# First attention of a four-layer block: scores once, exponentials by rows of queries, then transposes

## The diff under test

The scores of a group are computed once. VectorE takes the row maxima of a bank and scales them; ScalarE computes the exponentials head by head with the maximum as a bias on each partition (eight instructions of 128 or 256 columns for a group in place of three of 512), into rows in SBUF. TensorE transposes the twelve 128x128 blocks of a group into banks 3 to 5, and ScalarE (two banks) and VectorE (one) copy them to where the values matmuls read. The scores have banks 0 to 2 alone. The groups of all batches form one run of 16 steps and two more: a step has the scores of its group, the transposes of the one before, the product with the values of the second before, and the division of the third before. Projections of batches 2 and 3 follow steps 3 and 7; all of batch 1 is projected ahead of step 0. A batch's sum, norm, logits and ranks come 6 to 9 steps after its first group, so those of the third batch fall into the two steps behind the last scores. The expert table of the first full tiles is computed at the end. The loads of expert 2's gate and up weights and of the second attention's output weights, and the scatters of slots on GpSimd, move as the diff shows. Cut to its core:

```diff
+        vaug3 = room(2 * KD * GU + 1024, 2 * HA * 32)
+        values_a = [vaug, vaug3, vaug2, vaug]
+
+        def rows_of(b):
+            o = 4 * HA * S // 2
+            two = room(2 * KD * GU, 1024) if b < B - 1 else R1[:, o:o + 1024]
+            return [two[:, 0:512], two[:, 512:1024], wob[:, :, :].rearrange("p k n -> p (k n)")]
...
-        AT = {0: named("at0", AN), 2: named("at2", AN + " values")}
+        AT = {0: named("at0", "placed scores maxima exps turned moved_s moved_v pv pv_e out_t divided all_t all_e projected added"), 2: named("at2", AN + " values")}
...
-            first = 3 * (g % 2) if l == 0 else 0 if shifted else 3
+            first = 0 if l == 0 or shifted else 3
...
-                if b == 0:
-                    nc.tensor.wait_ge(PA["evac_v"], 2 * len(BY_V) - len(LATE))
-                    nc.tensor.wait_ge(PA["evac_s"], 2 * len(BY_S))
+                nc.tensor.wait_ge(PA["evac_v"], min(b + 2, B) * len(BY_V))
+                nc.tensor.wait_ge(PA["evac_s"], min(b + 2, B) * len(BY_S))
...
-                elif i == 0 and g >= 2:
-                    nc.tensor.wait_ge(s["maxima"], b * 3 * G + 3 * (g - 1))
-                elif i == 0 and b > 0:
-                    nc.tensor.wait_ge(s["exps"], (b - 1) * 3 * G + 3 * (G - 1 + g))
+                else:
+                    later(nc.tensor, s["exps"], max(3 * (b * G + g - 1) + i + 1, 0))
...
-                nc.tensor.wait_ge(s["exps"], b * 3 * G + 3 * (g + 1))
+                nc.tensor.wait_ge(s["moved_s"], 2 * (b * G + g + 1))
+                nc.tensor.wait_ge(s["moved_v"], b * G + g + 1)
...
-        def attend_a_tensor(b):
-            max_tensor(0, b)
-            nc.tensor.wait_ge(AT[0]["max_e"], b + 1)
-            for g in range(GA):
-                if g < 2 and b < B - 1:
-                    items = [i for i in BY_V if i < ITEMS - 3 or g == 1]
-                    nc.tensor.wait_ge(PA["evac_v"], (b + 1) * len(BY_V) + len(items))
-                    nc.tensor.wait_ge(PA["evac_s"], (b + 2) * len(BY_S))
-                shifted_tensor(0, b, g)
-                if g == 0 and b > 0:
-                    norm_tensor(1, b - 1)
-                if g == 1 and b > 0:
-                    logits_tensor(1, b - 1)
-                if g == 2 and b > 0:
-                    rank_tensor(1, b - 1)
-                if g >= 1:
-                    pv_tensor(0, b, g - 1)
-                if g == 2 and b > 0:
-                    nc.tensor.wait_ge(FF[1]["slot"], b)
-                if g >= 2:
-                    out_t_tensor(0, b, g - 2)
...
+        RUN_A = B * GA
+
+        def turned_tensor(b, g):
+
+            s = AT[0]
+            n = b * GA + g
+            src = rows_of(b)
+            nc.tensor.wait_ge(s["exps"], 3 * n + 3)
+            if g == GA - 1 and b + 2 < B:
+                nc.tensor.wait_ge(PA["evac_v"], (b + 3) * len(BY_V))
+                nc.tensor.wait_ge(PA["evac_s"], (b + 3) * len(BY_S))
+            for i in range(2):
+                later(nc.tensor, s["moved_s"], max(2 * (n - 1) + i + 1, 0))
+                for j in range(2):
+                    c = 2 * i + j
+                    nc.tensor.transpose(BK[3 + i][:, j * S:j * S + P], src[0][:, c * P:(c + 1) * P], ident[:, :])
+                    last = nc.tensor.transpose(BK[3 + i][:, j * S + P:(j + 1) * S], src[1 + i][:, j * S:j * S + P], ident[:, :])
+                last.then_inc(s["turned"], 1)
+            later(nc.tensor, s["moved_v"], n)
+            for j in range(4):
+                o = (j % 2) * S + P
+                last = nc.tensor.transpose(BK[5][:, j * P:(j + 1) * P], src[1 + j // 2][:, o:o + P], ident[:, :])
+            last.then_inc(s["turned"], 1)
+
+        def of(n):
+            return n // GA, n % GA
+
+        def batch_at(n, behind):
+            b, g = of(n - behind)
+            return b if n >= behind and g == 0 and b < B - 1 else None
+
+        def attend_a_tensor():
+            for n in range(RUN_A + 2):
+                if n < RUN_A:
+                    scores_tensor(0, *of(n))
+                b = batch_at(n, 7)
+                if b is not None:
+                    project_tensor(0, b)
+                b = batch_at(n, 8)
+                if b is not None:
+                    norm_tensor(1, b)
+                ranked = batch_at(n, 9)
+                if ranked is not None and n < RUN_A:
+                    rank_tensor(1, ranked)
+                if 1 <= n <= RUN_A:
+                    turned_tensor(*of(n - 1))
+                if n >= 3:
+                    b = batch_at(n, 8)
+                    if b is not None:
+                        nc.tensor.wait_ge(LN[1]["evac"], b + 1)
+                    if ranked is not None and n < RUN_A:
+                        nc.tensor.wait_ge(FF[1]["slot"], ranked + 1)
+                    if ranked is not None and n >= RUN_A:
+                        nc.tensor.wait_ge(FF[1]["copied"], ranked + 1)
+                    out_t_tensor(0, *of(n - 3))
+                if n >= 2:
+                    pv_tensor(0, *of(n - 2))
+                b = batch_at(n, 6)
+                if b is not None:
+                    all_t_tensor(0, b)
+                b = batch_at(n, 8)
+                if b is not None:
+                    nc.tensor.wait_ge(AT[0]["divided"], n - 2)
+                    logits_tensor(1, b)
+                if ranked is not None and n >= RUN_A:
+                    nc.tensor.wait_ge(AT[0]["divided"], n - 2)
+                    rank_tensor(1, ranked)
+                if n < RUN_A and n % GA == GA - 1 and n // GA + 2 < B:
+                    project_a_tensor(n // GA + 2)
+            nc.tensor.wait_ge(FF[1]["slot"], B - 1)
+
+        def maxima_a_vector(b, g):
+            s = AT[0]
+            n = b * GA + g
+            bank = BK[0:3]
+            for i in range(3):
+                nc.vector.wait_ge(s["scores"], 3 * n + i + 1)
+                q, h, m = (0, 4 * g, 4) if i == 0 else (1, 4 * g + 2 * (i - 1), 2)
+                link(nc.vector.tensor_reduce(nrem[:, q, h:h + m], bank[i][:, :].rearrange("p (n s) -> p n s", n=m),
+                                             AX, ALU.max, negate=True))
+                nc.vector.tensor_scalar(nmax[:, q, h:h + m], nrem[:, q, h:h + m], SCALE_A, None,
+                                        ALU.mult).then_inc(s["maxima"], 1)
+
+        def moved_vector(n):
+            s = AT[0]
+            nc.vector.wait_ge(s["turned"], 3 * n + 3)
+            later(nc.vector, s["pv"], max(n - 1, 0))
+            nc.vector.tensor_copy(PT[:, n % 2, 2, :], BK[5][:, :]).then_inc(s["moved_v"], 1)
+
+        def moved_scalar(n):
+            s = AT[0]
+            for i in range(2):
+                nc.scalar.wait_ge(s["turned"], 3 * n + i + 1)
+                if i == 0:
+                    later(nc.scalar, s["pv"], max(n - 1, 0))
+                nc.scalar.activation(PT[:, n % 2, i, :], BK[3 + i][:, :], ACT.Copy).then_inc(s["moved_s"], 1)
+
+        def exps_a_scalar(b, g):
+            s = AT[0]
+            n = b * GA + g
+            dst = rows_of(b)
+            if g == 0 and b == B - 1:
+                nc.scalar.wait_ge(PA["placed_k"], B * PLACED_K)
+            for i in range(3):
+                nc.scalar.wait_ge(s["maxima"], 3 * n + i + 1)
+                if i == 0:
+                    later(nc.scalar, s["turned"], 3 * n)
+                q, h, m, w = (0, 4 * g, 4, P) if i == 0 else (1, 4 * g + 2 * (i - 1), 2, S)
+                for j in range(m):
+                    last = nc.scalar.activation(dst[i][:, j * w:(j + 1) * w], BK[i][:, j * w:(j + 1) * w], ACT.Exp,
+                                                bias=nmax[:, q, h + j:h + j + 1], scale=SCALE_A)
+                last.then_inc(s["exps"], 1)
+
+        def attend_a_vector():
+            for n in range(RUN_A + 2):
+                b = batch_at(n, 8)
+                if b is not None:
+                    normed_vector(1, b)
+                if n < RUN_A:
+                    maxima_a_vector(*of(n))
+                b = batch_at(n, 7)
+                if b is not None:
+                    add_vector(0, b)
+                    stats_vector(1, b, (AT[0]["added"], b + 1))
+                ranked = batch_at(n, 9)
+                if ranked is not None and n < RUN_A:
+                    slots_vector(1, ranked)
+                if 1 <= n <= RUN_A:
+                    moved_vector(n - 1)
+                if n >= 3:
+                    divide_vector(0, *of(n - 3))
+                if n >= 2:
+                    pv_vector(0, *of(n - 2))
+                b = batch_at(n, 8)
+                if b is not None:
+                    logits_vector(1, b)
+                    largest_vector(1, b)
+                if ranked is not None and n >= RUN_A:
+                    slots_vector(1, ranked)
+                if n < RUN_A and n % GA == GA - 1 and n // GA + 2 < B:
+                    project_a_vector(n // GA + 2)
+            full_tiles_vector(1)
+
+        def attend_a_scalar():
```

(113 more changed lines are left out.)

## The program it belongs to

```python
# x: (4, 256, 256); H = 16, HD = 16, RD = 64
c_q, c_kv = x @ w_dq.T, x @ w_dkv.T                 # 192 and 64 wide
q = concat([heads(c_q @ w_uq.T), rope(heads(c_q @ w_qr.T))])     # 80 wide
k = concat([heads(c_kv @ w_uk.T), rope(heads(x @ w_kr.T))])
v = heads(c_kv @ w_uv.T)
attn = einsum('bhqd,bhkd->bhqk', q, k) * SCALE
attn = softmax(attn + triu(-inf, k=1))
out = einsum('bhqk,bhkd->bhqd', attn, v) @ w_out.T
# layers: x += attn_a(ln(x)); x += ffn(ln(x)); x += attn_b(ln(x)); x += ffn(ln(x))
```

## The kernel as it stood

| what | before |
|---|---|
| median of three runs | 893.17 us |
| the profiled execution's own time | 890.42 us |
| its span in the profile | 888.8 us |
| TensorE (PE) busy | 778.6 us, 88% |
| VectorE (DVE) busy | 355.7 us, 40% |
| ScalarE (ACT) busy | 285.2 us, 32% |
| GpSimd (POOL) busy | 249.7 us, 28% |
| share of PE in the chain that ended last | 80% |
| PE busy from 134 to 190 us, inside the first attention | 55.18 of 56.00 us |
| PE busy from 240 to 262 us, where the first experts begin | 18.71 of 22.00 us, mean granted clock 0.92 |
| exponential or copy on ACT, 512 columns from PSUM (L658) | 598 ns |
| copy on ACT, 256 columns from PSUM (L1480) | 385 ns |
| table load on ACT | 1283 ns |

### Profiler output for the unedited kernel

The page is one execution under the profiler, slowest core; times in us unless marked ns, Lnnn a source line. Parts: engine busy times, 40 slices in busy tenths (PEclk is TensorE's granted clock), DMA queues, the critical chain, the costliest instruction groups (busy, mean ns, idle before and its releaser), DMA issues.

```text
span 888.8 us, 14689 instructions
## 1 busy us (share of the span) xinstructions
PE 778.6 (88%) x4924; PEld 592.6 (67%) x4925; DVE 355.7 (40%) x902; ACT 285.2 (32%) x527; POOL 249.7 (28%) x322
## 2 busy tenths in 40 slices
PE   5999999999989999999936389988879999999990
PEld 3777777787757677777725257666656767777760
DVE  4452553544434222222246477676463422212211
ACT  2103114031423334334222124534534234343321
POOL 1541043143034222212133313253641411211213
PEclk9999999999999999999977689999998999999995
DMA  7389933036971143002030722220401101110004
GB/s 191 68 259 329 318 100 92 10 78 234 340 199 49 40 164 117 34 25 77 18 107 18 216 50 52 51 65 7 163 29 39 66 31 35 35 35 24 30 19 148
DMA packets 48124, 88.10 MB, mean 99 GB/s; under 512 B 8913, under 2 KB 37329, under 8 KB 45937
## 3 DMA queue, kind: packets, MB, share of 16 engines
q1 hardware_dynamic: 36743, 54.56, 21.8%
q0 software_dynamic: 7568, 30.97, 9.5%
q10 hardware_dynamic: 3760, 1.87, 0.7%
HBM read 52.04 MB, written 35.03 MB: 98 GB/s over the span
## 4 chain that ended last, share of the span: by engine, by line
PE 80%; DVE 7%; DMA 5%; issue 2%; ACT 2%; POOL 2%; SPq 1%; ACTq 0%; POOLq 0%; DVEq 0%
PE bank L1423 24%; PE bank L1450 13%; PE bank L912 10%; PE bank L465 4%; PE bank L513 4%; PE bank L1436 4%; PE bank L525 2%; PE bank L455 2%; PE bank L546 2%; PE bank L511 2%; PE bank L589 2%; DVE XN L609 2%; PE bank L563 1%; DMA q_parts<-XN 1%; PE bank L1410 1%
## 5 line engine op out<-in xcount | busy, mean ns | idle before, releaser
L1423 PE MATMUL bank<-wgu,R 128*128 x736 | 224.8, 458 | 0.8 <-ACT R L1458 0.7
L1423 PEld LDWEIGHTS bank<-wgu,R 128*128 128x128 f32 x736 | 137.6, 192 | 66.0 <-issue 3.8
L1450 PE MATMUL bank<-R 112*128 (+1 forms) x552 | 127.0, 379 | 1.2 <-ACT R L1472 1.2
L1450 PEld LDWEIGHTS bank<-R 112*128 112x128 f32 (+1 forms) x552 | 104.4, 190 | 22.3 <-issue 1.7
L1488 DVE TENSOR_TENSOR R<-R,bank 128x344 f32<-128x344 f32 x92 | 47.2, 513 | 175.6 <-PE bank L1423 165.4
L658 ACT ACTIVATE PTR<-bank 128x512 f32<-128x512 f32 x144 | 78.8, 598 | 96.3 <-PE bank L513 83.2
L1399 POOL DMA_INDIRECT rows_out<-R,XN x46 | 45.4, 988 | 168.1 <-ACT R L1480 156.5
L1495 DVE COPY R<-bank 112x512 f32<-112x512 f32 x46 | 31.8, 690 | 103.8 <-PE bank L1436 103.8
L609 DVE TENSOR_REDUCE XN<-bank 128x2 f32<-128x512 f32 x96 | 63.2, 685 | 9.1 <-PE bank L465 9.1
L1466 ACT ACTIVATE R<-bank 128x344 f32<-128x344 f32 x92 | 41.9, 458 | 76.9 <-PE bank L1423 76.7
L829 POOL TENSOR_SCALAR_AFFINE_SELECT PTR<-PTR 128x512 f32<-128x512 f32 x64 | 39.7, 645 | 91.7 <-ACT PTR L658 91.6
(11 more groups left out here) (169 smaller groups left out, 1195.5 us busy)
## 6 DMA issues: line engine op xcount, KB each, us to landing
wgu<-in_wgu SPq DMA_DIRECT2D x10, 1376.0 KB, 15.5
slots_in<-wgu POOLq DMA_DIRECT2D x1, 9088.0 KB, 27.5
row_of_slot<-in_unused POOLq DMA_DIRECT2D x2, 4544.0 KB, 17.7
R<-slots_in SPq DMA_DIRECT2D x46, 128.0 KB, 2.0
wgu<-R SPq DMA_DIRECT2D x32, 128.0 KB, 2.4
R<-R SPq DMA_DIRECT2D x32, 128.0 KB, 2.4
R<-in_wd SPq DMA_DIRECT2D x8, 448.0 KB, 6.8
PTR<-rows_out SPq DMA_DIRECT2D x12, 256.0 KB, 4.5
```

What stands on the lines that cost most here:

```text
L1423: last = nc.tensor.matmul(BK[2 * half + gu][:, 0:IH], xsT[:, p, kk, :], wgu[:, bass.ds(e * (KD * GU) + (kk * GU + gu * I + half * IH), IH) ...
L1450: last = nc.tensor.matmul(down_bank(i)[:, 0:D], hT[0:CH[c], p, c, :], wd[0:CH[c], bass.ds(e * (6 * D) + c * D, D)], start=c == 0, stop=c == 5)
```

## Forecast, written ahead of the run

The prediction took TensorE to bound the first attention. It summed 42 - 12 - 9 - 3 = 18 us saved, for 875 us, range 861 to 888.

## On the chip

The kernel now needs 2.4% less time.

The changed kernel takes 871.39 us (median of 4 runs, 869.49 to 883.12) against 892.5 us for the kernel before (890.19 to 893.41): the ratio is 0.9762, 95% interval 0.973 to 0.9793, so it is 2.1 to 2.7% faster. The ratio leaves out the run of 883.12 us, which was disturbed (mean granted clock 0.928). The profiled execution took 869.49 us, with a span of 867.8 us; before, the span was 888.8 us.

What follows compares the result with a forecast made beforehand.

Steps and rivals of the forecast that it cites:

- The removed work: First attention: second pass of 3.97 us gone, twelve transposes of 1.32 us added; 2.65 us saved per group, 42 us.
- The loop of the steps: First attention: steps of about 5.5 us, with 12 us given back for VectorE overrun, table loads and ends of projections.
- The exposed end: Behind the last scores: the third batch's slots and first load leave TensorE nearly empty, 9 us beyond the matmuls left.
- the serial chain of norm, transposes, logits and maxima: Behind the last scores: finding the third batch's slots takes about 12 us, one small step after another.
- The scatter and load: After the third batch's slots, before the first expert tile: 8.9 us, with TensorE nearly empty.
- The clock: After the idle time at the end of the first attention: a lower clock costs 3 us.
- The sum: Whole kernel: 42 us saved less losses of 12, 9 and 3 us leaves 18 us saved, so 875 us.
- The strongest other outcome: First attention: scores, maxima, exponentials, scores hold every step at about 8.2 us; about 902 us; chance of slower 0.07.

## Looking back

### Why the prediction was right: the removed work was sized rightly, the losses only in their sum

**The main cause.** The first attention was bound by TensorE, which was busy for 55.18 of 56.00 us inside it, and the change takes 42.6 us of its work away. The second score pass cost 3.97 us in each of 16 groups, the twelve transposes that replace its effect cost 1.31 us. TensorE's busy time fell from 778.6 to 738.3 us. That work of this kind is paid for in time was shown by issuing the scores twice in the changed kernel: 49 us of added matmuls made it 46 us longer (915.4 us). That they also lengthen the loop through the buffer of rows, told below, leaves open how much each of the two holds a step. 21 us of the 42.6 are left in the span, 888.8 to 867.8 us, and in the time, 892.5 to 871.4 us. The prediction of 875 us, range 861 to 888, holds.

**The removed work: right.** A saving of 2.65 us in each group was forecast from the starts of TensorE's instructions, and 3.97 - 1.31 = 2.66 us were measured.

**The loop of the steps: a loss foreseen in kind, far too large, and one cause missed.** A step was forecast at about 5.5 us, with 12 us given back for overrun on VectorE, table loads and the ends of projections. Over all 16 steps TensorE idled 9.85 us, against 6.0 us in the 192.7 us of attention before: 3.8 us more, in place of 12. About 6.5 us of the 9.85 are waits that ended on VectorE, of the kinds forecast: 1.38 us at each of two ends of projections, 1.60 us for the norm of the second batch, whose square root stood behind exponentials, copies and a table load on ScalarE, and small ones. The other 3.2 us have a cause that the prediction does not name. A plain step takes 5.84 us: ScalarE's exponentials write into a single buffer of rows, so they start only when the last transposes of the group before are through, and the next scores wait for the first four of them. The diff shows it, as the exponentials wait on the count of transposes. With one long exponential for a bank, 13 steps took 134.5 us in place of 137.3 us, so the eight short ones cost about 3 us.

**The exposed end: right in kind, too small.** 9 us were forecast beyond the matmuls left to do. TensorE idled 17.35 us behind the last step, 14.4 us more than before: 5.2 us until the third batch is normed, 2.6 us in small waits for its logits, its ranks and the first weights' turn, 9.6 us for its scatters and the load of the first tile. The term that was mis-sized is the serial chain of norm, transposes, logits and maxima, put at about 12 us. From its first statistics at 205.13 us to its slots at 221.6 us it took 16.5 us, and for 4.3 us of that the square root stood behind the last exponentials, two copies (1.13 us) and a table load (1.28 us) on ScalarE. The scatter and load took the 8.9 us of the forecast.

**The clock: right in kind.** 3 us were forecast. The granted clock was 0.59 from 211.88 to 216.00 us, 1.7 us of work lost to half rate. Behind the first gate and up matmuls the clock was no worse than before: 0.87 in their first 10 us, against 0.83 before. Filling TensorE's gaps with useless transposes, ahead of the first scores, of that norm and of the first expert tile, held the clock at 1.00 from 211.88 to 216.00 us and brought nothing, 870.1 us: what follows is mostly a chain of small steps on other engines and of transfers.

**The sum: near, and partly by luck.** Forecast losses 12 + 9 + 3 = 24 us; measured, 42.6 - 21.0 = 21.6 us. Of these 3.8 us are in the steps, 14.4 at the end, 1.7 in the half clock, and 1.6 behind the start of the first experts, to which no cause was traced. The loop was put 8 us too high and the end 5 us too low, and as these misses went in opposite directions, the forecast of 875 us came within 4 us of the 871.4 measured.

**The strongest other outcome, a loop of 8.2 us in every step, did not come**: a plain step took 5.84 us. But the order of the steps mattered in a way that the prediction did not ask about. With the products of keys and queries left out of the second pass in the old order, 1.21 us a group in place of 3.97, the kernel took 878.2 us, 13.4 us less for 44 us of removed work. In the profiled execution, which was 7 us longer than the median, TensorE idled 35.5 us from the first scores to the first experts, against 9.0 before, with waits of up to 7.4 us ahead of a batch's scores, where by the code it waits for the placing of that batch's rows, and 9.5 us for the first expert tile. Its mean clock there was 0.90 in place of 1.00, which took about 12 us more. In the changed kernel the idle time is 27.2 us at a clock of 0.96. The new order alone is no gain either: with the scores issued twice it had about 6 us more TensorE work than the kernel before and was 24 us slower. So the removed work is the main cause, and the order decides how much of it is kept: 13 us in the old one, 21 us in the new. That the new order keeps more because it lays placing and projections under other work is argued from the two traces, not shown by a run.

**What stays open.** When the third batch was routed earlier (from x without the attention's sum), the idle end shrank from 17.35 to 10.05 us, yet the kernel took 869.3 us, the same within its interval, with single runs from 862.85 to 870.47 us. In the profiled one, the longest, 5.2 us went to a stretch of half clock, and about 1.5 us to no cause that was traced. With filled gaps besides it took 867.5 us. How much of the exposed end a better order could win is therefore not shown.

### What to carry to other kernels

Work taken from the bounding engine is worth what the other engines and transfers let through: count what it used to cover (placing by DMA, a serial chain of small instructions, scatters) before counting the gain. In a software pipeline, where several groups are in flight at once, look for the buffer with a single copy; here it tied exponentials to transposes and set a plain step at 5.84 us, 0.3 to 0.5 us above TensorE's work. And put the serial chain of the last item where the pipeline still has work to cover it; 17 us of idle time stood behind the last step here.

### What the runs showed of the hardware

Gaps of TensorE that are too short to matter by themselves were followed by half clock in some executions and not in others. Up to the first scores the changed kernel and the one with a single exponential for each bank are the same. The wait of 1.78 us ahead of the scores left the clock at 1.00 in the profiled changed kernel; in the other the same wait was followed by 0.50 for 13.6 us. With the third batch routed early, two waits of 1.60 us, 3 us apart, were followed by 0.50 for 10.3 us; in the changed kernel, waits of 1.60 and 0.46 us at the same place were not. Two levels are seen, transposes 0.11 us apart at 1.00 (2.4 GHz) and 0.22 us apart at 0.50 (1.2 GHz). The Trainium skill, "TensorE: Matmul & The Clock Gate", section "What's actually happening", tells of a gate with these two levels, set by how busy TensorE has been; the trace agrees with the levels, 1.00 and 0.50.

What is saved in idle time can be lost to the clock. A kernel whose idle end was 7 us shorter, and one whose steps were 2.8 us shorter, both measured the same as the changed kernel (869.3 and 870.1 against 871.4 us). In the profiled execution of each a stretch at half clock cost about 5 us. That such a stretch came in their other executions too was not traced; their mean clocks were 0.939 to 0.946 and 0.935 to 0.937, against 0.937 to 0.945 in three of the changed kernel's four.
